# A recommendation tower on one core: each engine's second phase in an order of its own, and the low part of a table subtracted in halves

## The edit

The common list is gone. PE, ACT and DVE each get a straight sequence of calls, and these sequences no longer agree step by step: PE does fills of tile t+1 between those of tile t, takes the second half of a layer later, and multiplies parts of tile 2's layers between the fills of tile 3 and during its `spread`; the six warm-up products before the last fold are gone. The two PSUM banks alternate by a new list, `EMB_USES`. The dot fills signal one semaphore per tile, since fills of two tiles now interleave. In the first phase DVE subtracts the low part of every table in two halves (before, only of the first two tables), each half ahead of the one-hots of its half; PE and SP wait by the new count. The sizes of the products, the copies and the transfers are unchanged.

```diff
--- before.py
+++ after.py
@@ -43,14 +43,10 @@
 BANK_QUADS = QUADS // 2
 
 
-BESIDE_LOOKUP = {4: "turn.0.0 turn.0.1", 6: "turn.0.2 turn.0.3", 9: "turn.1.0 turn.1.1"}
-AFTER_LOOKUPS = """
-dots.0.0 turn.1.2 dots.0.1 turn.1.3 dots.0.2 dots.0.3 spread.0
-dots.1.0 turn.2.0 dots.1.1 lower.0 upper.0 fold.0 layer1.0 dots.1.2 more1.0 relu1.0 dots.1.3 spread.1
-layer2.0 more2.0 turn.2.1 turn.2.2 lower.1 upper.1 fold.1 layer1.1 turn.2.3 more1.1 relu1.1 dots.2.0 dots.2.1 layer2.1
-dots.2.2 more2.1 dots.2.3 spread.2 turn.3.0 turn.3.1 lower.2 upper.2 fold.2 layer1.2 turn.3.2 more1.2 relu1.2
-layer2.2 turn.3.3 more2.2 dots.3.0 dots.3.1 dots.3.2 dots.3.3 spread.3 sums.2 warm.6 lower.3 upper.3
-fold.3 layer1.3 more1.3 relu1.3 layer2.3 more2.3 layer3.3
+BESIDE_LOOKUP = {4: ["turn.0.0", "turn.0.1"], 6: ["turn.0.2", "turn.0.3"], 9: ["turn.1.0", "turn.1.1"]}
+EMB_USES = """
...
@@ -78,6 +70,17 @@
 
     half = CHUNKS[o] // 2
     return [slice(0, half), slice(half, CHUNKS[o])] if o < HALVED else [slice(0, CHUNKS[o])]
+
+
+def lower_parts(o):
+
+    half = CHUNKS[o] // 2
+    return [slice(0, half), slice(half, CHUNKS[o])]
+
+
+def lowered_through(o):
+
+    return 2 * (o + 1)
 
 
 def load_parts(o):
@@ -177,7 +180,7 @@
         lookup_copied = sem("lookup_copied")
         turned = sem("turned")
         turn_copied = sem("turn_copied")
-        dots_filled = sem("dots_filled")
+        dots_filled = [sem(f"dots{t}_filled") for t in range(TILES)]
         dots_turned = sem("dots_turned")
         fold_base = sem("fold_base")
         fold_made = sem("fold_made")
@@ -197,9 +200,7 @@
...
@@ -302,7 +303,7 @@
                     load_ids(sp, o)
                 if o >= RAW:
 
-                    sp.wait_ge(lo_made, parts_through(o - RAW + 1))
+                    sp.wait_ge(lo_made, lowered_through(o - RAW + 1))
                 load_table(sp, o)
             load_weights(sp)
 
@@ -371,13 +372,15 @@
                     steps = [(half, part, c) for half in table_parts(o)
                              for c in range(half.start, half.stop) for part in ("hi", "lo")]
                 for n, (half, part, c) in enumerate(steps):
-                    if c == half.start:
-                        pe.wait_ge(hi_made if part == "hi" else lo_made,
-                                   parts_through(o - 1) + table_parts(o).index(half) + 1)
                     if part == "hi":
+                        if c == half.start:
+                            pe.wait_ge(hi_made, parts_through(o - 1) + table_parts(o).index(half) + 1)
                         pe.wait_ge(onehot_made, BASE[o] + c + 1)
                         rows_c = hi_rows(o, c)
                     else:
+                        lowered = [p.start for p in lower_parts(o)]
+                        if c in lowered:
+                            pe.wait_ge(lo_made, lowered_through(o - 1) + lowered.index(c) + 1)
                         rows_c = lo_rows(o, c)
                     mm = nc.tensor.matmul(bank, rows_c, onehot[0:TP, (BASE[o] + c) % ONEHOT_CHUNKS, :],
                                           start=(n == 0), stop=(n == len(steps) - 1))
@@ -417,7 +420,7 @@
                         mm = nc.tensor.matmul(dots_bank(t, i)[32 * j:32 * j + NF, at:at + NF],
                                               emb_t[:, t, i, j, :], emb_t[:, t, i, j, :],
                                               start=True, stop=True)
-                mm.then_inc(dots_filled, 1)
+                mm.then_inc(dots_filled[t], 1)
 
             def turn_fold(t):
                 pairs = fold[:, :, :].rearrange("p r c -> p (r c)")
@@ -494,33 +497,60 @@
             spread_ids(0)
             spread_ids(1)
             warm_up(WARM_START[1])
-            for step, *at in order:
-                if step == "lookup":
-                    if at[0] + 2 < SPREAD:
-                        spread_ids(at[0] + 2)
-                    lookup(*at)
-                elif step == "turn":
-                    turn(*at)
-                elif step == "dots":
-                    dots_fill(*at)
-                elif step == "fold":
-                    turn_fold(*at)
-                elif step == "layer1":
-                    layer1(*at, 0)
-                elif step == "more1":
-                    layer1(*at, 1)
-                elif step in ("layer2", "more2"):
-                    half = int(step == "more2")
-                    if at[0] < TILES - 1:
-                        layer2(*at, half)
-                    else:
-                        layer2_last(half)
-                elif step == "layer3":
-                    layer3_last()
-                elif step == "sums":
-                    turn_sums()
-                elif step == "warm":
-                    warm_up(*at)
+            for o in range(NO):
+                if o + 2 < SPREAD:
+                    spread_ids(o + 2)
+                lookup(o)
+                for t, g in beside(o):
+                    turn(t, g)
+            turn(1, 2)
+            dots_fill(0, 0)
+            turn(1, 3)
+            dots_fill(0, 1)
+            dots_fill(1, 0)
+            turn(2, 0)
+            dots_fill(0, 2)
+            dots_fill(0, 3)
+            turn(2, 1)
+            dots_fill(1, 1)
+            turn_fold(0)
+            dots_fill(1, 2)
+            layer1(0, 0)
+            turn(2, 2)
+            dots_fill(1, 3)
+            turn(2, 3)
+            dots_fill(2, 0)
+            layer1(0, 1)
+            turn_fold(1)
+            dots_fill(2, 1)
+            dots_fill(2, 2)
+            layer1(1, 0)
+            dots_fill(2, 3)
+            layer2(0, 0)
+            layer2(0, 1)
+            turn(3, 0)
+            turn(3, 1)
+            layer1(1, 1)
+            turn_fold(2)
+            layer2(1, 0)
+            layer1(2, 0)
+            turn(3, 2)
+            layer2(1, 1)
+            turn(3, 3)
+            dots_fill(3, 0)
+            dots_fill(3, 1)
+            layer1(2, 1)
+            dots_fill(3, 2)
+            dots_fill(3, 3)
+            layer2(2, 0)
+            turn_fold(3)
+            layer2(2, 1)
+            layer1(3, 0)
+            turn_sums()
+            layer1(3, 1)
+            layer2_last(0)
+            layer2_last(1)
+            layer3_last()
 
         @block.scalar
         def _(act):
@@ -603,27 +633,36 @@
                 if o < 2:
                     shift_ids(o)
                 split_table(o)
-            for step, *at in order:
-                if step == "lookup":
-                    if at[0] + 2 < NO:
-                        shift_ids(at[0] + 2)
-                    copy_lookup(*at)
-                    if at[0] + SPLIT < NO:
-                        split_table(at[0] + SPLIT)
-                elif step == "turn":
-                    copy_turned(*at)
-                elif step == "lower":
-                    lower(*at)
-                elif step == "fold" and at[0] == TILES - 1:
-                    copy_last_fold(*at)
-                elif step == "relu1":
-                    layer1(*at)
-                elif step == "sums":
-                    copy_sums()
-                elif step == "more2" and at[0] == TILES - 1:
-                    layer2_last()
-                elif step == "layer3":
-                    layer3_last()
+            for o in range(NO):
+                if o + 2 < NO:
+                    shift_ids(o + 2)
+                copy_lookup(o)
+                if o + SPLIT < NO:
+                    split_table(o + SPLIT)
+                for t, g in beside(o):
+                    copy_turned(t, g)
+            copy_turned(1, 2)
+            copy_turned(1, 3)
+            copy_turned(2, 0)
+            copy_turned(2, 1)
+            lower(0)
+            copy_turned(2, 2)
+            copy_turned(2, 3)
+            lower(1)
+            layer1(0)
+            lower(2)
+            copy_turned(3, 0)
+            copy_turned(3, 1)
+            layer1(1)
+            copy_turned(3, 2)
+            copy_turned(3, 3)
+            layer1(2)
+            lower(3)
+            copy_last_fold(3)
+            copy_sums()
+            layer1(3)
+            layer2_last()
+            layer3_last()
 
         @block.vector
         def _(dve):
@@ -634,8 +673,8 @@
 
             def lower_part(o, part):
 
-                chunks = table_parts(o)[part]
-                dve.wait_ge(hi_made, parts_through(o - 1) + part + 1)
+                chunks = lower_parts(o)[part]
+                dve.wait_ge(hi_made, parts_through(o - 1) + min(part + 1, len(table_parts(o))))
                 nc.vector.tensor_tensor(lo_rows(o, chunks), table_rows(o, chunks),
                                         hi_rows(o, chunks).bitcast(F32), ALU.subtract).then_inc(lo_made, 1)
 
@@ -652,7 +691,7 @@
             def spread(t):
 
 
-                dve.wait_ge(dots_filled, (t + 1) * FILLS)
+                dve.wait_ge(dots_filled[t], FILLS)
                 if t >= 1:
                     dve.wait_ge(fold_base, t)
                     dve.wait_ge(fold_made, t)
```

(67 more changed lines are left out.)

## What the kernel has to compute

```python
e = jnp.stack([tbl_0[ids[:, 0]], ..., tbl_26[ids[:, 26]]], axis=1)   # 512 x 27 x 128
z = einsum('bfd,bgd->bfg', e, e)[:, _TRIL_I, _TRIL_J]                # 512 x 351
h = jnp.concatenate([z, dense_ctx], axis=1)                          # 512 x 367
h = jnp.maximum(h @ W_top1 + b_top1, 0.0)                            # 512 x 512
h = jnp.maximum(h @ W_top2 + b_top2, 0.0)                            # 512 x 256
y = h @ W_top3                                                       # 512 x 1
```

## Baseline

| | |
|---|---|
| time, median of three runs | 117.88 us (116.47 to 119.93) |
| time of the profiled execution | 117.5 us |
| its span | 115.7 us |
| PE busy | 99.3 us (86%) |
| DVE busy | 64.2 us (55%) |
| ACT busy | 48.3 us (42%) |
| POOL busy | 67.1 us (58%) |
| mean granted clock of PE | 0.971 |

### Its profile

How to read it: one execution, slowest core, us unless ns; L and a number is a source line. 1 busy time by engine, 2 the same in 40 slices (tenths; PEclk the granted TensorE clock), 3 DMA queues, 4 the chain that set the end, 5 groups by cost and what they waited for, 6 DMA issues and landing times.

```text
span 115.7 us, 3372 instructions
## 1 busy us (share of the span) xinstructions
PE 99.3 (86%) x1459; PEld 82.1 (71%) x1459; DVE 64.2 (55%) x154; ACT 48.3 (42%) x71; POOL 67.1 (58%) x70
## 2 busy tenths in 40 slices
PE   4999999999999999999595569947999388866893
PEld 3577888888888888888384459827978188656790
DVE  2499999999999999997000422442204412024320
ACT  4719766697779778703330300250120503302022
POOL 3777777787877778777777777776770000000000
PEclk9999999999999999999999999998599967999999
DMA  2999999999999211101211211211221000000000
GB/s 77 288 297 396 385 378 380 392 340 308 349 307 223 81 48 48 45 23 51 67 51 47 71 48 51 68 51 45 64 55 28 6 0 0 0 6 6 0 0 0
DMA packets 6926, 14.69 MB, mean 127 GB/s; under 512 B 1978, under 2 KB 2750, under 8 KB 6912
## 3 DMA queue, kind: packets, MB, share of 16 engines
q1 hardware_dynamic: 4848, 10.50, 27.5%
q0 software_dynamic: 1920, 3.94, 11.3%
q10 hardware_dynamic: 144, 0.06, 0.2%
HBM read 14.48 MB, written 0.00 MB: 125 GB/s over the span
## 4 chain that ended last, share of the span: by engine, by line
PE 84%; issue 5%; ACT 5%; DVE 3%; DMA 1%; DVEq 0%; ACTq 0%
PE dots_ps L382 42%; PE dots_ps L417 10%; PE emb_ps L403 6%; PE layer_s_ps L462 5%; PE layer_v_ps L451 5%; PE layer_s_ps L451 5%; PE dots_ps L451 3%; PE dots_ps L351 2%; ACT emb_t L562 2%; PE emb_ps L432 2%; DMA ids_row<-in_ids_oh 1%; PE layer_v_ps L359 1%; DVE feat_t L676 1%; ACT emb_t L555 1%; PE layer_v_ps L476 1%
## 5 line engine op out<-in xcount | busy, mean ns | idle before, releaser
L342 POOL DMA_INDIRECT rows<-in_tbl,ids_sb x60 | 65.6, 1093 | 19.0 <-issue 17.8
L382 PE MATMUL dots_ps<-onehot,table_hi 125*128 125x512 f32 x100 | 39.1, 413 | 0.0
L382 PE MATMUL dots_ps<-onehot,table_lo 125*128 125x512 f32 x100 | 38.3, 405 | 0.0
L649 DVE TENSOR_SCALAR onehot<-ids_rel 125x512 fp32r<-125x512 f32 x100 | 36.6, 433 | 1.6 <-ACT ids_rel L550 1.6
L382 PEld LDWEIGHTS dots_ps<-onehot,table_hi 125*128 125x128 f32 x100 | 19.8, 199 | 4.6 <-ACT table_hi L535 0.4
L382 PEld LDWEIGHTS dots_ps<-onehot,table_lo 125*128 125x128 f32 x100 | 19.8, 198 | 4.3
L555 ACT COPY emb_t<-dots_ps 128x512 f32<-128x512 f32 x12 | 13.8, 1154 | 15.6 <-PE dots_ps L382 15.6
L562 ACT COPY emb_t<-emb_ps 128x512 f32<-128x512 f32 (+1 forms) x16 | 9.7, 651 | 25.0 <-PE emb_ps L403 25.0
L417 PE MATMUL dots_ps<-emb_t 128*27 128x27 f32 x1024 | 12.7, 193 | 6.0 <-issue 4.6
L417 PEld LDWEIGHTS dots_ps<-emb_t 128*27 128x27 f32 x1024 | 10.6, 104 | 9.3 <-issue 6.9
L639 DVE TENSOR_TENSOR table_lo<-table,table_hi 125x1024 fp32r<-125x1024 f32 (+2 forms) x14 | 15.3, 1095 | 0.0
(11 more groups left out here) (50 smaller groups left out, 48.6 us busy)
## 6 DMA issues: line engine op xcount, KB each, us to landing
table<-in_tbl SPq DMA_DIRECT2D x9, 512.0 KB, 9.1
ids_all<-in_ids_oh SPq DMA_DIRECT2D x9, 256.0 KB, 8.0
table<-in_tbl SPq DMA_DIRECT2D x2, 640.0 KB, 6.4
w_sb<-in_w SPq DMA_DIRECT2D x2, 512.0 KB
rows<-in_tbl,ids_sb POOLq DMA_INDIRECT x60, 4.5
table<-in_tbl SPq DMA_DIRECT2D x2, 256.0 KB, 2.8
w_sb<-in_w SPq DMA_DIRECT2D x1, 222.0 KB
w_sb<-in_w SPq DMA_DIRECT2D x1, 128.0 KB
```

The source lines that it names most:

```text
L342: nc.gpsimd.indirect_dma_start(rows[:, t % ROW_TILES, slot, :], None, tables[SLOT_FEATURE[slot]], bass.IndirectOffsetOnAxis(ap=ids_sb[:, a ...
L382: mm = nc.tensor.matmul(bank, rows_c, onehot[0:TP, (BASE[o] + c) % ONEHOT_CHUNKS, :], start=(n == 0), stop=(n == len(steps) - 1))
L649: nc.vector.tensor_single_scalar(onehot[0:TP, n % ONEHOT_CHUNKS, :], ids_rel[0:TP, o % 2, :], float(c), op=ALU.is_equal).then_inc(onehot_m ...
```

## Forecast, written ahead of the run

Tile 3's last gather was taken to hold its last turn until about 89 us; 16 to 18 us behind it gave a span near 107 us, plus 1.5 us for stalls and 2 us over the span: 110.5 us, range 107.5 to 114.5.

## Measured

Change in run time: -7.7%.

The changed kernel took 109.76 us (median of four runs, 107.61 to 112.41) beside 117.27 us of the kernel before in the same series. The ratio is 0.923, 95% interval [0.911, 0.935]. In a later series of its own it took 111.84 us (110.58 to 112.79) beside 118.6 us. The ratios compare the undisturbed executions of one series alone (for the changed kernel here 107.61, 107.9 and a further one of 108.6 us), so they are not the quotients of the medians (0.936 here), and the later series, in which all but one execution of the kernel before were disturbed, gives medians but no ratio. The profiled execution shown here (111.62 us) is 1.9 us above the median. None of those under 109 us left a trace, and in the later series no execution of the changed kernel came under 110.58 us.

A forecast was written before the change was run, and what follows sets the result against it.

The forecast's parts named there:

- The first phase: Lookups, DVE and PE both full: halved subtractions give DVE 1.5 us more, mostly hidden; 0 to 0.5 us counted.
- The last turn: Tile 3, second phase: can't start before about 89 us, when its last gather lands; about 33 us of other PE work fits ahead.
- The stretch behind the last turn: From tile 3's last turn to the end: 16 to 18 us, where it was about 16 us.
- the unexplained gaps in the fills: Stalls inside PE's fills, about 4.5 us in all, longest 1.99 us: they don't go away; 1.5 us added.
- The other side: Lookups end 1.5 us later, idle time and low clock stay: about 118.5 us; within 2% 0.06, slower by over 2% 0.03.

## Review

### Why the prediction was right

**The forecast was 110.5 us (107.5 to 114.5); measured were 109.76 us.** In the later series it was 111.84 us. The range holds both. (A turn is PE's transpose of a group of gathered rows, a fill a quarter of a tile's dot products, a fold the three transposes ahead of the layers; the halves are the low parts of the tables, subtracted in two halves each.) The main cause of the gain is the order of PE's work between the lookups and the last turn, and around tile 3's fills. In the profiled executions PE's waits for DVE and ACT in the second phase fell from 8.0 us to 3.4 us, the warm-up of 1.54 us went, and the granted clock had one low stretch instead of two. With the new sequences alone, on whole subtractions, the kernel took 0.952 [0.943, 0.961] of the time before; with the halves alone 1.016 [1.003, 1.029].

**The sum, from the two traces.** The span fell by 5.8 us. Waits for other engines fell by 4.6 us and the warm-up by 1.5 us. Stretches below full clock cost 1.65 us before (80 to 85 us at 0.67) and 1.7 us (90 to 100 us at 0.86 and 0.80), and 1.7 us after (95 to 100 us at 0.67): 1.7 us less. The gaps inside fills and layers grew by 1.3 us. That makes 6.5 us, which is 0.7 us too much, about what these readings can carry.

Taking out the warm-up by itself gives nothing, though, as far as the traces show (no run took it out alone). From the end of tile 3's last fill (105.67 us before, 99.07 us after) to its fold passed 1.74 us with the warm-up and 1.73 us without, since the fold waits for the `spread` and the copies either way (first line before, second line after):

```profile
107.41 0.55 PE L432 MATMUL emb_ps<-ident,fold 128*128 128x128 f32 x3
100.80 0.55 PE L435 MATMUL emb_ps<-ident,fold 128*128 128x128 f32 x3 [0.65 <-DVE fold L708]
```

What counts is that a half layer of 1.10 us now stands in that time, which before stood ahead of the fills.

The clock suggests that idle time costs twice. Before the change PE was busy 1.32 us of the 3 us from 89 to 92 us, and from 94 to 97 us it ran at 0.50, the 1.2 GHz level, although it was then busy throughout:

```profile
89.00:92.00 3.00, 1.32 (x13) 1.08 (x11) 1.71 (x5) 1.53 (x3) 0.00 (x0) 1.00 0.03 5
94.00:97.00 3.00, 3.00 (x16) 3.00 (x16) 0.61 (x2) 0.67 (x1) 0.00 (x0) 0.50 0.00 0
```

(Stretch, its length, busy us of PE, PEld, DVE, ACT, POOL, granted clock, DMA share, GB/s; kernel before.)

**The first phase: right.** The forecast was 1.5 us more work on DVE for the halved subtractions, of which 0 to 0.5 us would show. DVE's subtractions grew from 15.3 to 16.9 us, and the last product of the lookups started at 56.30 us instead of 56.21 us.

**The last turn: right in time, wrong in the limit, and partly by luck.** The forecast said that tile 3's last turn couldn't start before about 89 us, when the last gather lands, and that the other work, about 33 us of PE, barely fits ahead. The turn started at 89.99 us (before 99.82 us). But PE was busy for only 27.2 us of the 33.5 us ahead of it; 6.3 us were idle, for which the forecast had left nothing. The 33 us are near the 32.7 us that PE was busy ahead of that turn before the change, with tile 2's last half layers in them and a mean clock of 0.92. The two errors cancelled. And the gathers were not the limit, PE's own order was: the last gather issued at 81.7 us instead of 85.9 us and had landed by about 84.3 us (an estimate, by the median of 2.6 us to landing). The cause is the other half of the change, which the forecast priced for DVE alone. Before the change one gather that began at 36.74 us, 0.14 us after a subtraction of 1.21 us had begun, took 1.89 us:

```profile
36.60 1.21 DVE L639 TENSOR_TENSOR table_lo<-table,table_hi 125x1024 fp32r<-125x1024 f32 x1
36.74 1.89 POOL L342 DMA_INDIRECT rows<-in_tbl,ids_sb  x1 [0.30 <-issue]
```

Its neighbours took 1.09 us. The five gathers that took longest before, 1.77 to 2.15 us, all began 0.13 to 0.53 us after a whole subtraction had begun. With halved subtractions the longest took 1.49 us. The kernel with only the halves put its last gather at 82.2 us, the one with only the new sequences at 86.7 us, so it is the halves. The Trainium skill, page "GPSIMD Engine Reference", section 1 "Specifications", says that GpSimd shares its SBUF interfaces with VectorE, with contention when a DVE instruction has two SBUF inputs. By that, the subtraction of two tiles in SBUF would hold up a gather's issue, and the trace agrees with the 1.89 us beside it. With whole subtractions the new sequences met that limit: the last turn waited 0.43 us for its rows. Leaving out the last three gathers took the wait away and the kernel measured 111.28 us beside 111.84 us of the changed one, so the kernel without the halves is no slower once that wait is gone. Whether the halves add to the new sequences stays open: the ratios 0.923 [0.911, 0.935] with them and 0.952 [0.943, 0.961] without them are of different series, and the changed kernel's executions of 107.6 to 108.6 us, on which the 0.923 rests, did not come again in six later ones (110.58 to 112.79 us).

**The stretch behind the last turn: forecast too short.** The forecast gave 16 to 18 us from the last turn to the end, with 1.5 us added for the unexplained gaps in the fills, so 17.5 to 19.5 us. Measured were 19.9 us in both traces of the changed kernel. With it the profiled execution took 111.62 us, 1.1 us more than forecast; that the median came out 0.7 us below the forecast is due to the two executions of 107.61 and 107.9 us, of which no trace shows where they were shorter. A gap of 2.22 us lay in tile 3's second fill, right behind a wait of 0.68 us, and from 95 to 99 us PE ran at 0.50 and 0.67, which cost another 1.66 us (1.00 and 0.66). With 32 small products more at the start of the program that gap went, one of 0.85 us came in a later fill, the clock behind the last turn stayed at 1.00, and the stretch took 17.1 us: 2.8 us less with the same work in it. (The kernel as a whole took 112.21 us in its one run; its clock was low from 70 to 73 us instead.) So the gaps are not a fixed sum: they grew from 4.6 to 5.9 us with the same fills, and which fill they hit depends on the place in the program. Part of the idle time that the change removed came back here.

**What the tail gave.** With tile 2's last half layers ahead of tile 3's fills again, and the warm-up back, the kernel took 0.963 [0.951, 0.975] of the time before. The last turn came at 95.16 us, 5.2 us later. Only 2.6 us of that is the work moved (a half layer of 1.58 us and one of about 1 us). The rest is waits of 1.12 and 0.87 us between the half layers and a clock of 0.80 from 90 to 95 us. Of the gain 1.8 to 3.9 us go, by the changed kernel's two medians, so splitting that tile's layers among the next tile's fills is worth between a quarter and a half of it. The rest lies in the order ahead of the last turn and in what the halves may add, which these runs do not part. The forecast had counted this work as a load on the stretch behind the turn and had not priced what it saves ahead of it.

**The other side did not come.** The forecast's way to no gain was lookups that end 1.5 us later and as much idle time as before, for 118.5 us. The lookups ended 0.1 us later, and PE's idle time fell from 16.4 us to 13.7 us of the span.

**Separate sequences are not what helps.** The change writes three sequences, but read side by side they agree in the order of every step that two engines share, so one common list, with the steps of one engine alone placed freely, would yield the same three (no run has it in that form). What the old form really couldn't express is a fill of tile t+1 between those of tile t, since all fills counted on one semaphore; one per tile allows it. The gain is the order.

### What to carry to other kernels

Price a new order by stretches: list whom the busiest engine waits for, put independent work there, and ask which of it then waits for its own predecessors. Where dependent short layers stand in a row, the waits between them can cost nearly as much as the layers (here 2.0 us beside 2.6 us); another tile's work between them hides the waits. Taking out filler work ahead of a wait gives nothing unless other work takes its place. When a change shortens an engine's long instructions, look at what the other engines get from it. When dense small instructions show gaps without a releaser, count instructions, not microseconds, and look for transfers on the instruction queue just before each gap ends.

### What the runs showed of the hardware

The gaps without a releaser in PE's dense fills sit at fixed places in its program. In records of products they came at 469, 596 and 1353 before, at 468, 595, 848, 976 and 1226 after, and at 468, 596, 976, 1104 and 1354 with 64 more records in front (32 products, two records each): one raster of about 127 products, each with a weight load. The gaps are 0.5 to 2.7 us, and the products ahead of them are the small ones of the fills (64 in about 0.74 us). Other places on the raster show none, mostly where the longer products of the layers stand shortly ahead (12 in about 1.6 us). The gap of 2.22 us came although such products stood ahead, so what decides it is not shown. The Trainium skill, page "Runtime: NRT & Kernel Launch", section "Instruction fetch mechanics", says that an engine's instructions are refilled in blocks of 256 and that the fetch is hidden by the pace of issue. An estimate by that page: 127 products with their loads are 254 instructions, which with waits and branches fits a block. The raster agrees with the blocks, and so do the transfers on the instruction queue, of 16384 bytes each; that the fetch is hidden does not hold here, by the gap of 2.22 us. The transfers tie the gaps to the fetch: in the eight traces PE went on 1.2 to 1.6 us after one of them had landed in all 33 of these gaps, while for its other waits of over 0.4 us that distance is anything from 0.1 to 17 us, never between 1.2 and 1.6 us. No run changed the transfers themselves.

Beside a subtraction of 1.21 us on DVE a gather's issue on GpSimd took 1.89 us instead of 1.09 us, and halving the subtractions brought the last of 60 gathers forward, by 3.7 us on the old list (85.9 to 82.2 us) and by 5.0 us on the new sequences (86.7 to 81.7 us).
